# Moving the gram copies to VectorE, more row fetches to ScalarE, and the last tile into four units

**Profile.** How to read it: one execution, slowest core, us unless ns; L and a number is a source line. 1 busy time by engine, 2 the same in 40 slices (tenths; PEclk the granted TensorE clock), 3 DMA queues, 4 the chain that set the end, 5 groups by cost and what they waited for, 6 DMA issues and landing times.

```text
span 527.1 us, 8045 instructions
## 1 busy us (share of the span) xinstructions
PE 254.1 (48%) x1496; PEld 186.2 (35%) x1496; DVE 149.1 (28%) x370; ACT 166.6 (32%) x405; POOL 382.7 (73%) x411
## 2 busy tenths in 40 slices
PE   0106334151479544344159761615147954386885
PEld 0105133051344333333053341505134433265664
DVE  6102304032230332324032141313223033233362
ACT  0023404133150351515033143323324034243572
POOL 6777777777777777777777777777777777777740
PEclk9999756575558875656567965665556987579697
DMA  6333332333333333233333333333333333332110
GB/s 191 28 27 28 28 29 28 27 30 27 28 29 28 28 28 31 27 28 28 28 30 28 27 29 28 30 28 28 27 29 28 27 30 28 29 27 27 27 19 1
DMA packets 17526, 16.50 MB, mean 31 GB/s; under 512 B 10530, under 2 KB 10786, under 8 KB 17347
## 3 DMA queue, kind: packets, MB, share of 16 engines
q0 software_dynamic: 12864, 13.20, 30.5%
q1 hardware_dynamic: 2884, 2.49, 1.5%
q10 hardware_dynamic: 1728, 0.30, 0.3%
HBM read 15.95 MB, written 0.01 MB: 30 GB/s over the span
## 4 chain that ended last, share of the span: by engine, by line
POOL 53%; issue 22%; PE 12%; ACT 5%; ACTq 5%; DMA 2%; DVE 0%; POOLq 0%
POOL gathered L251 51%; PE ps_mlp L571 5%; ACTq L171 4%; ACT gram L186 4%; PE ps_gram L540 3%; POOL pairs_of L251 1%; DMA pairs_of<-in_table,row_idx 1%; PE ps_trans L500 1%; PE ps_trans L484 1%; PE ps_mlp L563 1%; ACTq L168 1%; DMA gathered<-in_table,row_idx 1%; DMA raw_idx<-in_x_cat 0%; ACT feats L196 0%; ACT feats L211 0%
## 5 line engine op out<-in xcount | busy, mean ns | idle before, releaser
L251 POOL DMA_INDIRECT gathered<-in_table,row_idx x390 | 370.2, 949 | 120.3 <-issue 118.1
L540 PE MATMUL ps_gram<-feats 64*128 64x128 f32 x1024 | 112.2, 403 | 88.8 <-ACT gram L186 56.3
L540 PEld LDWEIGHTS ps_gram<-feats 64*128 64x128 f32 x1024 | 104.7, 307 | 103.8 <-issue 89.0
L186 DVE COPY gram<-ps_gram 32x112 f32<-32x112 f32 (+1 forms) x272 | 94.1, 346 | 155.8 <-PE ps_gram L540 152.5
L186 ACT COPY gram<-ps_gram 32x112 f32<-32x112 f32 (+1 forms) x272 | 94.7, 348 | 129.1 <-PE ps_gram L540 88.5
L500 PE MATMUL ps_trans<-ident,gathered 128*128 128x128 f32 x195 | 40.3, 363 | 172.1 <-DMA pairs_of<-in_table,row_idx 95.6
L500 PEld LDWEIGHTS ps_trans<-ident,gathered 128*128 128x128 f32 x195 | 30.5, 187 | 183.7 <-issue 183.5
L196 ACT COPY feats<-ps_trans 64x448 f32<-64x448 f32 (+1 forms) x60 | 34.1, 569 | 165.0 <-PE ps_trans L500 107.6
L196 DVE COPY feats<-ps_trans 64x448 f32<-64x448 f32 (+1 forms) x60 | 36.6, 610 | 145.0 <-PE ps_trans L500 144.4
L571 PE MATMUL ps_mlp<-gram,wt1p_sb 128*128 128x512 f32 (+2 forms) x168 | 63.9, 547 | 4.3 <-ACT gram L186 4.3
L571 PEld LDWEIGHTS ps_mlp<-gram,wt1p_sb 128*128 128x128 f32 x168 | 35.2, 249 | 34.9 <-issue 28.7
(11 more groups left out here) (31 smaller groups left out, 52.3 us busy)
## 6 DMA issues: line engine op xcount, KB each, us to landing
pairs_of<-in_table SPq DMA_DIRECT2D x1152, 0.2 KB
pairs_of<-in_table ACTq DMA_DIRECT2D x640, 0.2 KB
gathered<-in_table,row_idx POOLq DMA_INDIRECT x390, 3.3
price_bc<-in_price SPq DMA_DIRECT2D x1, 1024.0 KB, 6.5
wt1p_sb<-in_wt_pairs SPq DMA_DIRECT2D x1, 896.0 KB, 8.7
raw_idx<-in_x_cat SPq DMA_DIRECT2D x1, 195.0 KB, 2.6
pairs_of<-in_table,row_idx POOLq DMA_INDIRECT x12, 3.3
w_sb<-in_w ACTq DMA_DIRECT2D x2, 32.0 KB, 3.7
```

The source lines that it names most:

```text
L186: last = copy(gram_to[QUAD * c:QUAD * (c + 1), n % 2, t - BATCHES[n][0], :, rg * r:rg * (r + 1), :, s], source[QUAD * s:QUAD * (s + 1), :, ...
L251: pool.indirect_dma_start(out=field_at(t, f, 1), out_offset=None, in_=rows, in_offset=bass.IndirectOffsetOnAxis(ap=row_idx[:, at:at + 1], ...
L540: last = nc.tensor.matmul(ps_gram[:, out_at:out_at + P], group, group, start=True, stop=True)
```

**Old kernel.**

| what | value |
|---|---|
| time, median of 3 (lowest to highest) | 525.75 us (525.37 to 527.24) |
| profiled execution: its time, its span | 529.13 us, 527.1 us |
| GpSimd (POOL) busy | 382.7 us, 73%, 411 instructions |
| ScalarE (ACT) busy, DMA issues not counted | 166.6 us, 32%, 405 instructions |
| VectorE (DVE) busy | 149.1 us, 28%, 370 instructions |
| TensorE (PE) busy | 254.1 us, 48%, 1496 instructions |
| copies of products by VectorE, by ScalarE | 272 of 346 ns, 272 of 348 ns |
| rows fetched one by one: SyncE, ScalarE | 1152, 640 |
| chain that ended last | POOL 53%, issue 22%, PE 12%, ACT 5%, ACTq 5% |
| mean granted TensorE clock | 0.701 of full |

**Computes.**

```python
emb = emb_tables[jnp.arange(26)[:, None], x_cat]         # (26, 2048, 64), tables (26, 12500, 64)
emb = jnp.transpose(emb, (1, 0, 2))
dense_embed = price[:, None] @ Wp + bp                   # (2048, 64)
feats = jnp.concatenate([emb, dense_embed[:, None, :]], axis=1)
gram = jnp.einsum('bid,bjd->bij', feats, feats)          # (2048, 27, 27)
interactions = gram[:, _IU, _JU]                         # 351 pairs, i < j
h = jax.nn.relu(dense_embed @ W1 + b1)                   # 128 wide
dense_out = jax.nn.relu(h @ W2 + b2)                     # 64 wide
concat = jnp.concatenate([interactions, dense_out], axis=1)
t = jax.nn.relu(concat @ Wt1 + bt1)                      # 256 wide
out = (t @ Wt2 + bt2)[:, 0]
```

**Modification.** VectorE alone copies the products of tiles 0 to 13, and both engines those of 14 and 15. ScalarE fetches a column of nine tiles instead of five: 36 rows after its copy of the first chunk and 44 after the second, in groups of at most 32 registers; 24 rows ahead of the first tile and 8 between rounds are gone. The layers on the price come first, for all 2048 rows. Tile 14 copies its products in four rounds. Tile 15 is worked in four units of 32 rows, each with 7 or 6 gathers (one gather brings several columns), and tiles 14 and 15 are one batch, whose top layer runs in a part of 160 and a part of 96 columns.

```diff
-UNITS = 2
-UNIT = HALF // UNITS
+UNITS = 4
+UNIT = P // UNITS
+SIDE = UNIT // 2
+COLS = FIELDS // UNITS
-BATCHES = [(0, 4), (4, 8), (8, 12), (12, 14), (14, 15), (15, 16)]
+LATE = 3 * UNIT
+EARLY = 2 * P - LATE
+FINE_ROUNDS = UNITS
+BATCHES = [(0, 4), (4, 8), (8, 12), (12, 14), (14, 16)]
 SP_TILES = (2, 4, 5, 7, 8, 10, 11, 13, 14)
-ACT_TILES = (3, 6, 9, 12, 14)
+ACT_TILES = (2, 4, 5, 7, 8, 10, 12, 13, 14)
 REGS = 32
-FIRST_ROWS, AFTER_FIRST_CHUNK, AFTER_CHUNKS, BETWEEN_ROUNDS = 24, 26, 10, 8
+AFTER_FIRST_CHUNK, AFTER_CHUNKS = 36, 44
-WARM = (0, 7, 3, 1, 1)
+WARM = (0, 8, 8)
...
         @block.gpsimd
+            pool.wait_ge(rows_made, 2 + 3 * UNITS)
             pool.wait_ge(chunk_transposed[0], LAST)
-            for c, (f0, f1) in enumerate(LAST_CHUNKS):
-                if c == 1:
+            for n in range(UNITS):
+                if n == 2:
                     pool.wait_ge(chunk_transposed[1], LAST)
-                for f in range(f0, f1):
-                    gather(LAST, f, last_gathered[c])
+                for col in UNIT_COLS[n]:
+                    gather(LAST, col, unit_gathered[n])
...
         @block.scalar
-                    now = min(n, P - p0)
+                    now = min(n, P - p0, REGS)
...
-            fetch_some(FIRST_ROWS)
+            dense_batch(0)
+            for k in range(DENSE):
+                hidden_relu(k)
+                if k + 1 < DENSE:
+                    dense_batch(k + 1)
+                dense_out_relu(k)
             for t in range(LAST):
                 n = batch_of[t]
-                first = t == BATCHES[n][0]
+                first = t == BATCHES[n][0] and n > 0
                 odd_fields(0, t)
+                dense_slots(t)
                 if first:
-                    dense_batch(n)
-                dense_slots(t)
-                if first and n > 0:
                     top_relu(n - 1)
                 fetch_some(AFTER_FIRST_CHUNK)
                 odd_fields(1, t)
-                if first and n > 0:
+                if first:
                     store_scores(n - 1)
                 fetch_some(AFTER_CHUNKS)
-                gram_round(0, t)
-                if first:
-                    hidden_relu(n)
-                fetch_some(BETWEEN_ROUNDS)
-                gram_round(1, t)
-                if first:
-                    dense_out_relu(n)
+                if t == LAST - 1:
+                    for r in range(FINE_ROUNDS):
+                        gram_round(r, t)
...
         @block.vector
             def gram_round(r, t):
-                dve.wait_ge(gram_done, ROUNDS * t + r + 1)
-                evacuate_gram(nc.vector.tensor_copy, t, r, (0, 1)).then_inc(gram_evac_dve, 1)
+                dve.wait_ge(gram_done, rounds_before(t) + r + 1)
+                evacuate_gram(nc.vector.tensor_copy, t, r, range(GROUP) if t < LAST - 1 else (0, 1)).then_inc(gram_evac_dve, 1)
...
         @block.tensor
+            for k in range(DENSE):
+                hidden_layer(k)
+                dense_out_layer(k)
...
+                if t < LAST - 1:
+                    gram_round(t, 0)
+                    gram_round(t, 1)
+                else:
+                    for r in range(FINE_ROUNDS):
+                        fine_round(t, r)
+            transpose_unit(0)
+            fine_round(LAST, 0)
+            for m in range(2):
+                top_part(m, 0)
+            transpose_unit(1)
+            fine_round(LAST, 1)
+            score_part(0)
+            for n in range(2, UNITS):
+                transpose_unit(n)
+                fine_round(LAST, n)
+            for m in range(2):
+                top_part(m, 1)
+            score_part(1)
```

More of the change, by code:

```diff
@@ L26 @@
 LAST = TILES - 1
-LAST_CHUNKS = [(0, 8), (8, 16), (16, 24), (24, 26)]
-LAST_ROUNDS = 4
-LAST_RG = GROUPS // LAST_ROUNDS
-BATCHES = [(0, 4), (4, 8), (8, 12), (12, 14), (14, 15), (15, 16)]
+PAIR = 2 * COLS + 1
+UNIT_COLS = [[PAIR * (n // 2) + (COLS + 1) * (n % 2) + g for g in range(COLS + 1 - n % 2)] for n in range(UNITS)]
+LATE = 3 * UNIT
+EARLY = 2 * P - LATE
+FINE_ROUNDS = UNITS
+FINE_RG = GROUPS // FINE_ROUNDS
+BATCHES = [(0, 4), (4, 8), (8, 12), (12, 14), (14, 16)]
+DENSE = BATCH // BANK
 WIDE = 4
@@ L88, in rec_kernel @@
         price_bc = sb("price_bc", [P, BATCH])
[L89 to L91 removed]
+        dense = sb("dense", [D, BANK])
+        hidden = sb("hidden", [BM1, BANK])
+        dense_out = sb("dense_out", [BM2, BATCH])
         top = [sb(f"top{m}", [P, WIDE * P]) for m in range(2)]
@@ L136, in rec_kernel @@
         top_summed = [sem(f"top_summed{m}") for m in range(2)]
-        top_made = sem("top_made")
+        top_made = [sem(f"top_made{m}") for m in range(2)]
         score_summed = sem("score_summed")
@@ L177, in width, with rounds_before @@
             return (BATCHES[n][1] - BATCHES[n][0]) * P
+        def rounds_before(t):
+            return ROUNDS * min(t, LAST - 1) + FINE_ROUNDS * max(t - LAST + 1, 0)
         def evacuate_gram(copy, t, r, quads):
             n = batch_of[t]
-            rg = LAST_RG if t == LAST else RG
-            source = last_from[:, r % 2] if t == LAST else gram_from
+            w, k = n % 2, t - BATCHES[n][0]
             for s in quads:
                 for c in range(GROUP):
-                    last = copy(gram_to[QUAD * c:QUAD * (c + 1), n % 2, t - BATCHES[n][0], :, rg * r:rg * (r + 1), :, s],
-                                source[QUAD * s:QUAD * (s + 1), :, :, s, 0:SLABS, c])
+                    to, part = slice(QUAD * c, QUAD * (c + 1)), slice(QUAD * s, QUAD * (s + 1))
+                    if t == LAST:
+                        last = copy(gram_unit[to, w, k, r, :, :, :, s], fine_from[part, r % 2, :, :, s, 0:SLABS, c])
+                    elif t == LAST - 1:
+                        last = copy(gram_to[to, w, k, :, FINE_RG * r:FINE_RG * (r + 1), :, s],
+                                    fine_from[part, r % 2, :, :, s, 0:SLABS, c])
+                    else:
+                        last = copy(gram_to[to, w, k, :, RG * r:RG * (r + 1), :, s], gram_from[part, :, :, s, 0:SLABS, c])
             return last
@@ L197, in evacuate_chunk, with evacuate_unit, evacuate_shared, last_part @@
             return last
[L199 to L211, removed]
-            return last
+        def evacuate_unit(copy, n, kk):
+            src = ps_trans[D * kk:D * (kk + 1), BANK * (n % 2):BANK * (n % 2) + COLS // 2 * P]
+            src = src.rearrange("p (m q h b) -> p h m q b", m=COLS // 2, q=UNITS, h=2)
+            for h in range(2):
+                dst = feats[D * h:D * (h + 1), SIDE * n:SIDE * (n + 1), 1:1 + SHARED]
+                dst = dst.rearrange("p b (m k q) -> p k m q b", m=COLS // 2, k=2, q=UNITS)
+                last = copy(dst[:, kk], src[:, h])
+            return last
+        def evacuate_shared(copy, n):
+            at = BANK * (n % 2) + COLS // 2 * P
+            src = ps_trans[0:D, at:at + P].rearrange("p (w e h b) -> p h w e b", w=2, e=2, h=2)
+            for h in range(2):
+                dst = feats[D * h:D * (h + 1), SIDE * n:SIDE * (n + 2), SLOTS - 2:SLOTS]
+                last = copy(dst.rearrange("p (w b) e -> p w e b", w=2), src[:, h])
+            return last
+        last_batch = batch_of[LAST]
+        def last_part(m, late):
+            if not late:
+                return slice(0, EARLY), ps_mlp[m][:, 0:EARLY]
+            return slice(EARLY, 2 * P), ps_trans[:, BANK * m:BANK * m + LATE]
         block = ctx.enter_context(nc.Block())
@@ L332, in dense_out_relu @@
-            def dense_out_relu(n):
-                act.wait_ge(dense_out_summed, n + 1)
-                nc.scalar.activation(dense_out[:, 0:width(n)], ps_mlp[1][0:BM2, 0:width(n)], ACT.Relu,
+                if t < LAST:
+                    dense_features(feats[0:D, :, 0], slice(0, D), t * P, HALF).then_inc(dense_slot_set, 1)
+                    dense_features(feats[D:P, :, 0], slice(D, P), t * P + HALF, HALF).then_inc(dense_slot_set, 1)
+                    return
+                for h in range(2):
+                    part = slice(D * h, D * (h + 1))
+                    prices = price_bc[part, t * P:(t + 1) * P].rearrange("p (n h k) -> p h n k", n=UNITS, h=2)[:, h]
+                    nc.scalar.activation(feats[part, :, 0].rearrange("p (n k) -> p n k", n=UNITS), prices, ACT.Identity,
+                                         bias=const(BP, part), scale=const(WP, part)).then_inc(dense_slot_set, 1)
@@ L339, in top_relu, with part_relu @@
                 nc.scalar.activation(top[0][:, 0:width(n)], ps_mlp[0][:, 0:width(n)], ACT.Relu, bias=const(BT1))\
-                    .then_inc(top_made, 1)
+                    .then_inc(top_made[0], 1)
+            def part_relu(late):
+                part, sums = last_part(0, late)
+                act.wait_ge(top_summed[0], last_batch + 1 + late)
+                nc.scalar.activation(top[0][:, part], sums, ACT.Relu, bias=const(BT1)).then_inc(top_made[0], 1)
             def store_scores(n):
@@ L358, in _ @@
```

(176 more changed lines are left out.)

93 lines of the change are left out of this document (48 added, 45 removed).

**Effect.** New time over old: 1.187, so slower.

The changed kernel takes 625.23 us, the median of 10 runs (624.2 to 626.61); the kernel before took 526.51 us beside it (10 runs). The ratio is 1.187, with a 95% interval of 1.185 to 1.1891: 98.7 us slower. The profiled execution has a span of 622.3 us at a mean granted clock of 0.681, against 527.1 us and 0.701.

A forecast was written before the change was run, and what follows sets the result against it. GpSimd's gathers bound the kernel before; with the change ScalarE's instruction stream was to become the pace. 525.75 - 5 + 49 + 30 + 15 is about 615 us; predicted 612 us, range 575 to 635 us.

The forecast's parts named there:

- the finer last tile: Behind the last gather: working the last tile in finer units may give 2 us.
- The pace: Per tile: ScalarE needs about 34.5 us against GpSimd's 31 us on average, so 14 tiles at 3.5 us more cost 49 us.
- Leaving the product copies: ScalarE's stream per tile: no longer copying products saves about 6 us, while 36 more rows cost over 12.
- The batch starts: At four batch starts: ScalarE's wait for the top layer's first half, slack before, puts some 30 us on its path.
- The gathers: GpSimd's path: four of 402 gathers, 1.25 us apart, are taken away, saving about 5 us.
- VectorE alone: At batch starts: VectorE copies 16 blocks a round alone, 6 us instead of 3, so the top layer starts later.
- The end: Tile 14 on: its products and the gathers of units 2 and 3 wait for ScalarE's last 32 rows, about 15 us more.
- The way to the other side: ScalarE's row issues: under 0.3 us each, GpSimd stays the bound, about 519 us; chance of faster 0.06.

**Why the prediction was right, and where it was not.**

**The outcome and its main cause.** 612 us was forecast, 575 to 635 us as the range, and 625.23 us measured. The main cause is that ScalarE issues 80 single-row DMAs a tile, 0.36 us each, in the same instruction stream as its copies. With five columns in place of nine and the rest of the change kept, the kernel took 556.90 us: 68.3 of the 98.7 us are the four added columns. The same columns added alone to the kernel before, where ScalarE still copies products, cost 110 us (635.19 us). The 31 us that are left were not foreseen as a part of their own: 19.5 us are VectorE copying alone, and the rest came with what else the change does, most of it behind the last gather. The forecast's terms add up to 615 us, 613 us with the 2 us of the finer last tile.

**The pace.** The prediction put ScalarE at 34.5 us a tile against about 31 us of GpSimd; the trace shows 33.83 us with no wait for another engine in it, and TensorE standing still for 11.94 us in such a tile. The mechanism was right: with seven columns, 64 rows a tile and so less than GpSimd needs, the kernel took 554.52 us, no more than with five. The term was somewhat large: 33.83 - 31 = 2.8 us over 14 tiles are 40 us, where 49 us were counted. Leaving the product copies was to save ScalarE 6 us a tile; against the kernel before with nine columns alone, where a tile takes 37.4 us, it is 3.6 us less.

**The batch starts.** Some 30 us of wait for the top layer, slack before, were said to come onto ScalarE's path. The trace shows 30.0 us of it (29.3 us before, when ScalarE was not the pace), and issuing the rows ahead of that wait brought the kernel to 598.15 us, 27.1 us less. Right in mechanism and size.

**The gathers.** Four fewer were to save 5 us. GpSimd's busy time in gathers fell by 3.2 us (381.5 to 378.3 us) and its wait for transposes rose from 0.6 to 83.4 us. Together the last gather came 77.6 us later; the forecast's terms for it, 49 + 30 - 5, are 74 us. That they agree so well is partly luck: the pace was counted some 9 us too high, and a stop of GpSimd of 9.39 us in tile 14, which the prediction put into the end, lies ahead of the last gather.

**VectorE alone.** The prediction counted VectorE's 6 us a round (5.76 us measured) only as a delay of the batch starts that ScalarE then waits out, and so as a matter of ScalarE's path. That step failed. Taken alone, in the kernel before, it cost 11 to 13 us (539.25 against 527.84 us, ratio 1.0241), none of it through the gathers, whose last was issued at 506.99 us, as before: it lay in tiles 14 and 15, where each top layer waited for the copies (3.65 and 4.50 us). In the changed kernel with five columns it cost 19.5 us (556.90 against 537.36 us), 10.7 us of it ahead of the last gather. What it costs with nine columns was not run.

**The end.** From the last gather on, 15 us more were forecast and 17.7 us measured, but for the wrong reason, and that is luck. The prediction made the last 32 rows of ScalarE responsible. Those rows did hold tile 14 by 10.07 us and GpSimd by 9.39 us, but that is in the gathers' 77.6 us. With five columns, where tile 14 did not wait for rows, the end was still 15.3 us longer than before (35.6 against 20.3 us). With the copies shared as well it was 7.0 us longer: so 8.3 us came from VectorE copying alone, and 7.0 us with the rest of the change. From tile 14's second transposes on, all five kernels with the last tile in four units took 53.7 to 54.7 us, with late rows or without, against 49.4 us before.

**The finer last tile.** It was to give 2 us behind the last gather. From the last unit's transposes to the end it is shorter, 15.1 us against 16.6 us, but with five columns and shared copies those transposes come 38.6 us after tile 14's instead of 32.9 us. That kernel, which has only the rest of the change, was 2.0% slower than the kernel before, so it gave nothing back. Little of that lies ahead of the gathers' end: GpSimd waits once for 2.7 us, in tile 1, and its last gather is 1.8 us later than before. How much of the rest is the units and how much the filler matmuls between them was not separated.

**The way to the other side.** The rival was that ScalarE, rid of its waits for products, issues a row in under 0.3 us, so that GpSimd stays the bound. An issue took 0.36 us, more than the 0.34 us in the trace before.

The Trainium skill says in "DMA: Bandwidth & Descriptors", section "Issuing engines are not separate DMA queues", that DMAs of all engines run on the same 16 DMA engines, and that issuing from several engines only saves the time it takes to initiate them, which is usually small beside the DMA itself. No run here tests the first half. For the second, the trace has the last row issued by 566.47 us and TensorE at work on it at 567.57 us, 1.1 us later, against 0.36 us for the issue. So for one row the issue is the smaller part, but here what counts is the sum of the issues in one stream, 28.8 us a tile, while the 16 DMA engines were 32% busy (225 to 310 us).

**What to carry to other kernels.**

In these profiles an engine's busy share leaves out its DMA issues: before giving an engine more of them, add up its stream per stage, issues times their length, plus gaps, plus its copies, and hold it against the stage's bound; under it they cost nothing (64 rows here), over it each stage pays (80 rows). Put issues ahead of a wait in the same stream, not behind it: that order alone was worth 27 us here. And where work is moved from two engines to one, look at the last stages apart: a longer copy that hides behind the loads in the middle shows behind the last load.

**What was not expected of the hardware.**

- ScalarE's stream issued 32 rows in 10.78 us with seven columns (0.34 us a row) and 44 in 15.93 us with nine (0.36 us). A group of more than 32 rows here contains a second load of registers; the last 32 rows of the changed kernel took 10.54 us (0.33 us a row).
- GpSimd's gathers did not feel VectorE's extra work: 949 ns each before, 951 ns after, while VectorE's busy time rose from 149.1 to 229.6 us. The Trainium skill, "SBUF — State Buffer", section "SBUF: two separate sides", says that GpSimd cannot write descriptors while VectorE runs a two-port mode, and names fp32 copies from SBUF to SBUF. The added copies read PSUM, and by this trace they cost the gathers nothing.
